# Row ids first, weights after the eighth table, later turns, and a feature-major embedding buffer in a DLRM tower

**Trace summary.** How to read it: one execution, slowest core, us unless ns; L and a number is a source line. 1 busy time by engine, 2 the same in 40 slices (tenths; PEclk the granted TensorE clock), 3 DMA queues, 4 the chain that set the end, 5 groups by cost and what they waited for, 6 DMA issues and landing times.

```text
span 167.2 us, 3645 instructions
## 1 busy us (share of the span) xinstructions
PE 109.3 (65%) x1622; PEld 97.5 (58%) x1622; DVE 71.9 (43%) x119; ACT 51.7 (31%) x74; POOL 68.2 (41%) x74
## 2 busy tenths in 40 slices
PE   0259740541110897655968956699979899896792
PEld 0149630431010786535948835499979898786682
DVE  5899730450000699795085991051910005000410
ACT  4355002400001943550084401204444515612210
POOL 1577777777751776572043872404720000000000
PEclk9999996555555579995795975569999999999999
DMA  5726962175210289541000111000110000000000
GB/s 155 186 60 188 262 187 59 51 216 189 63 47 0 61 264 245 149 129 31 0 20 16 51 51 31 20 16 16 50 32 0 4 6 0 4 4 4 0 4 1
DMA packets 5928, 12.00 MB, mean 72 GB/s; under 512 B 1900, under 2 KB 2924, under 8 KB 5912
## 3 DMA queue, kind: packets, MB, share of 16 engines
q1 hardware_dynamic: 3582, 6.79, 14.6%
q0 software_dynamic: 2176, 4.46, 9.7%
q10 hardware_dynamic: 154, 0.51, 1.0%
HBM read 11.75 MB, written 0.00 MB: 70 GB/s over the span
## 4 chain that ended last, share of the span: by engine, by line
PE 42%; another core or an unknown queue 23%; DVE 12%; issue 12%; ACT 7%; DMA 2%; ACTq 1%; SPq 0%; DVEq 0%
PE gram_ps L363 10%; DVE one_hot L529 9%; PE pick_ps L339 5%; PE pick_ps L344 5%; PE mlp_ps L383 5%; PE mlp_ps L423 5%; PE turn_ps L302 4%; DVE table_lo L535 3%; PE mlp_ps L379 3%; DMA table<-tbl 2%; ACT embT L444 2%; ACT table_hi L452 2%; ACT embT L465 1%; PE ids_ps L314 1%
## 5 line engine op out<-in xcount | busy, mean ns | idle before, releaser
L282 POOL DMA_INDIRECT emb<-tbl,row_ids x68 | 67.6, 994 | 53.0 <-PE turn_ps L302 23.8
L529 DVE TENSOR_SCALAR one_hot<-ids_ps,chunk_rows 125x512 fp32r<-125x512 f32 x72 | 48.5, 741 | 13.3 <-PE pick_ps L344 10.8
L444 ACT COPY embT<-turn_ps 128x512 f32<-128x512 f32 (+1 forms) x20 | 20.8, 1041 | 36.5 <-remote 25.3
L557 DVE STREAM_TRANSPOSE pairs<-gram_ps 128x128 f32<-128x128 f32 (+1 forms) x28 | 8.7, 312 | 41.2 <-PE gram_ps L363 40.4
L363 PE MATMUL gram_ps<-embT 128*27 128x27 f32 x1024 | 17.9, 202 | 11.9 <-issue 11.7
L535 DVE TENSOR_TENSOR table_lo<-table,table_hi 125x1024 fp32r<-125x1024 f32 x10 | 12.2, 1217 | 30.2 <-ACT table_hi L452 20.1
L302 PE MATMUL turn_ps<-ident,emb 128*128 128x128 f32 x68 | 13.7, 327 | 16.3 <-ACT embT L444 12.8
L363 PEld LDWEIGHTS gram_ps<-embT 128*27 128x27 f32 x1024 | 14.0, 113 | 16.5 <-issue 15.2
L339 PE MATMUL pick_ps<-one_hot,table_hi 125*128 125x256 f32 x112 | 23.1, 338 | 0.2 <-issue 0.2
L344 PE MATMUL pick_ps<-one_hot,table_lo 125*128 125x256 f32 x112 | 21.0, 318 | 0.0
L302 PEld LDWEIGHTS turn_ps<-ident,emb 128*128 128x128 f32 x68 | 9.1, 165 | 18.3 <-issue 15.5
(11 more groups left out here) (54 smaller groups left out, 75.0 us busy)
## 6 DMA issues: line engine op xcount, KB each, us to landing
table<-tbl SPq DMA_DIRECT2D x9, 448.0 KB
emb<-tbl,row_ids POOLq DMA_INDIRECT x68
w_sb<-w SPq DMA_DIRECT2D x1, 768.0 KB
w_sb<-w SPq DMA_DIRECT2D x2, 256.0 KB
w_sb<-w SPq DMA_DIRECT2D x1, 512.0 KB
table<-tbl SPq DMA_DIRECT2D x9, 52.0 KB
table<-tbl ACTq DMA_DIRECT2D x1, 448.0 KB
dense_sb<-dense SPq DMA_DIRECT2D x1, 256.0 KB
```

Of the source, the lines that this page charges most:

```text
L282: pool.indirect_dma_start(emb[:, x % EMB_RING, f - f0], None, tables[f - 1], bass.IndirectOffsetOnAxis(ap=row_ids[:, t, f - 1:f], axis=0)) ...
L444: nc.scalar.copy(embT[:, t * P:(t + 1) * P, f0:f1].rearrange("p b f -> p f b"), turn_ps[:, 0:(f1 - f0) * P].rearrange("p (f b) -> p f b", ...
L529: last = nc.vector.tensor_scalar(one_hot[0:PR, k % HOT_RING, c], ids_ps[j % 2][0:PR], chunk_rows[0:PR, at:at + 1], None, ALU.is_equal)
```

**Old kernel.**

- median of three executions: 168.68 us (167.46 to 168.98)
- the profiled execution: 168.95 us, span 167.2 us
- mean granted TensorE clock: 0.825
- busy: PE, VectorE, GpSimd, ScalarE: 109.3, 71.9, 68.2, 51.7 us

**Computes.**

```python
e = jnp.stack([tbl_0[ids[:, 0]], ..., tbl_25[ids[:, 25]]], axis=1)
combined = jnp.concatenate([dense[:, None, :], e], axis=1)          # 512 x 27 x 128
pairs = jnp.einsum('bfd,bgd->bfg', combined, combined)[:, iu, ju]   # 351 pairs
h = jnp.concatenate([dense, pairs, dense], axis=1)                  # 512 x 607
h = jnp.maximum(h @ W_top1 + b_top1, 0.0)                           # 512
h = jnp.maximum(h @ W_top2 + b_top2, 0.0)                           # 256
y = h @ W_top3                                                      # 1
```

**Modification.**

`row_ids` is loaded ahead of `col_ids`, and the first table moves from ScalarE's DMA queue to SyncE's. The five weight loads become eight: the small one goes out behind the second table, the other seven behind the eighth table, each once a further one-hot half is made. `embT` changes from 27 features of one sample side by side to 512 samples of one feature side by side, and `denseT`, its separate copy of the dense feature, goes. The turns stand later in the lists of steps, the picks earlier.

```diff
@@ -83,7 +83,8 @@
 NFOLDS = len(FOLDS)
 KC = 3
 KROWS = KC * P
-WEIGHT_LOADS = 5
+WEIGHT_LOADS = 8
+WEIGHTS_AFTER = 7
 H1 = 512
 H2 = 256
 N1 = H1 // P
@@ -112,23 +113,23 @@
 
 
 PE_ORDER = """
-    ids0 ids1 dense ids2 turn0 pick0a pick0b turn1 ids3 pick1a turn2 pick1b ids4 turn3 pick2a turn4 pick2b
-    ids5 pick3a turn5 pick3b turn6 ids6 gram0 pick4a gram1 pick4b ids7 turn7 gram2 gram3 turn8 pick5a turn9
-    pick5b gram4 ids8 gram5 cols0 gram6 turn10 gram7 first0 pick6a first1 turn11 first2 pick6b turn12 first3
-    pick7a cols1 pick7b turn13 second0 pick8a turn14 second1 pick8b turn15 third0 gram8 first4 gram9 first5
-    gram10 first6 gram11 first7 turn16 second2 cols2 second3 turn17 third1 turn18 first8 turn19 first9 gram12
-    first10 gram13 first11 gram14 second4 gram15 second5 third2 taildense cols3 tailfirst0 tailfirst1
+    ids0 ids1 dense ids2 pick0a turn0 pick0b ids3 pick1a turn1 pick1b turn2 ids4 pick2a turn3 pick2b ids5
+    turn4 pick3a pick3b turn5 ids6 gram0 pick4a gram1 pick4b ids7 gram2 turn6 gram3 pick5a turn7 pick5b ids8
+    turn8 pick6a cols0 pick6b first0 turn9 first1 gram4 first2 gram5 first3 gram6 turn10 gram7 turn11 pick7a
+    turn12 second0 cols1 pick7b second1 pick8a turn13 third0 pick8b first4 turn14 first5 gram8 first6 gram9
+    first7 gram10 turn15 gram11 second2 turn16 second3 cols2 third1 turn17 first8 first9 first10 first11
+    turn18 second4 turn19 second5 gram12 third2 gram13 taildense gram14 gram15 cols3 tailfirst0 tailfirst1
     tailfirst2 second6 second7 third3
 """.split()
 ACT_ORDER = """
-    split0 split1 dense turn0 split2 pick0 turn1 split3 turn2 split4 pick1 split5 turn3 turn4 split6 pick2
-    split7 turn5 pick3 turn6 split8 turn7 split9 pick4 turn8 turn9 pick5 cols0 turn10 first0 turn11 pick6
-    turn12 first1 cols1 pick7 turn13 second0 turn14 second1 pick8 third0 turn15 first2 first3 turn16 second2
-    cols2 second3 turn17 third1 turn18 turn19 first4 first5 second4 second5 third2 cols3 first6 second6 third3
+    split0 split1 dense turn0 split2 pick0 split3 turn1 split4 pick1 turn2 split5 split6 turn3 pick2 turn4
+    split7 pick3 turn5 split8 pick4 split9 turn6 turn7 pick5 turn8 cols0 pick6 turn9 first0 first1 turn10
+    turn11 turn12 second0 cols1 pick7 second1 turn13 third0 pick8 turn14 first2 first3 turn15 second2 turn16
+    second3 cols2 third1 turn17 first4 first5 turn18 second4 turn19 second5 third2 cols3 first6 second6 third3
 """.split()
 DVE_ORDER = """
     hot0 hot1 rest0 hot2 rest1 hot3 rest2 hot4 rest3 hot5 rest4 hot6 rest5 hot7 rest6 hot8 rest7 hot9 hot10
-    hot11 weights hot12 rest8 fold0 hot13 rest9 hot14 hot15 fold1 hot16 hot17 fold2 fold3 tailfirst tailsecond
+    hot11 hot12 rest8 hot13 fold0 hot14 weights hot15 rest9 hot16 hot17 fold1 fold2 fold3 tailfirst tailsecond
 """.split()
 
 
@@ -159,8 +160,7 @@
         chunk_rows = sb("chunk_rows", [P, CHUNKS], F32)
         dense_sb = sb("dense_sb", [P, TILES, EMB], F32)
         emb = sb("emb", [P, EMB_RING, TURN, EMB], F32)
-        embT = sb("embT", [P, BATCH, FEATS], F32)
-        denseT = sb("denseT", [P, BATCH], F32)
+        embT = sb("embT", [P, FEATS, BATCH], F32)
         ident = sb("ident", [P, P], F32)
         ones = sb("ones", [P, P], F32)
         table = sb("table", [P, TABLE_RING, CHUNKS, EMB], F32)
@@ -247,22 +247,24 @@
 
         @block.sync
         def _(sp):
-            weight_loads = [
-                (w1_sb[:, 0], w1[0:EMB]),
-                (w1_sb[:, 1], w1[EMB + KROWS:]),
-                (w1_sb[:, 2:], w1[EMB:EMB + KROWS].rearrange("(c p) n -> p c n", p=P)),
-                (w2_sb[:], w2.rearrange("(c p) n -> p c n", p=P)),
-                (small_sb[:], small)]
+            w1_rows = [w1[0:EMB], w1[EMB + KROWS:]] + [w1[EMB + c * P:EMB + (c + 1) * P] for c in range(KC)]
+            weight_loads = [(w1_sb[:, n], rows) for n, rows in enumerate(w1_rows)]
+            for c in range(0, N1, 2):
+                weight_loads.append((w2_sb[:, c:c + 2], w2[c * P:(c + 2) * P].rearrange("(c p) n -> p c n", p=P)))
+            sp.dma_start(row_ids[:], ids_rows).then_inc(row_ids_in, 16)
             sp.dma_start(col_ids[:], ids_cols).then_inc(col_ids_in, 16)
-            sp.dma_start(row_ids[:], ids_rows).then_inc(row_ids_in, 16)
-            for x in range(1, NLOADS):
+            for x in range(NLOADS):
                 if x >= TABLE_RING:
                     sp.wait_ge(lo_set, x - TABLE_RING + 1)
                 load_table(sp, x)
                 if x == 1:
                     sp.dma_start(dense_sb[:], dense).then_inc(dense_in, 16)
-                if 3 <= x < 3 + len(weight_loads):
-                    sp.dma_start(*weight_loads[x - 3]).then_inc(weights_in, 16)
+                    sp.dma_start(small_sb[:], small).then_inc(weights_in, 16)
+                if x == SPLIT_SLOTS - 1:
+
+                    for n, load in enumerate(weight_loads):
+                        sp.wait_ge(hot_set, WEIGHTS_AFTER + n)
+                        sp.dma_start(*load).then_inc(weights_in, 16)
 
             sp.wait_ge(y_out, TILES)
             sp.dma_start(out, y_sb[:]).then_inc(out_stored, 16)
@@ -293,7 +295,7 @@
                 _, f0, f1 = TURNS[x]
                 pe.wait_ge(rows_in[x], 16 * (f1 - f0))
                 if x == 0:
-                    pe.wait_ge(dense_out, 2)
+                    pe.wait_ge(dense_out, 1)
                 else:
                     pe.wait_ge(turned_out, x)
                 if cols_made:
@@ -361,7 +363,7 @@
                     for q in range(QUADS):
                         b = t * P + q * GROUPS + g
                         mm = pe.matmul(gram_ps[q * SLOTS:q * SLOTS + FEATS, half, at:at + FEATS],
-                                       embT[:, b], embT[:, b], start=True, stop=True, tile_position=(0, q * SLOTS))
+                                       embT[:, :, b], embT[:, :, b], start=True, stop=True, tile_position=(0, q * SLOTS))
                 if quarter == 3:
                     mm.then_inc(gram_done, 1)
 
@@ -376,7 +378,7 @@
                         pe.wait_ge(y_out, t)
                 dst = layer1_bank(t, block_of)
                 at = slice(block_of * P, (block_of + 1) * P)
-                pe.matmul(dst, w1_dense[:, at], denseT[:, t * P:(t + 1) * P], start=True, stop=False)
+                pe.matmul(dst, w1_dense[:, at], embT[:, 0, t * P:(t + 1) * P], start=True, stop=False)
                 if block_of == 0:
                     pe.wait_ge(cols_out, t + 1)
                 for c in range(KC):
@@ -390,7 +392,7 @@
                 pe.wait_ge(hot_set, HALVES * NJOBS)
                 pe.wait_ge(picked_out, NJOBS)
                 for n in range(N1):
-                    pe.matmul(layer1_bank(TAIL, n), w1_dense[:, n * P:(n + 1) * P], denseT[:, TAIL * P:],
+                    pe.matmul(layer1_bank(TAIL, n), w1_dense[:, n * P:(n + 1) * P], embT[:, 0, TAIL * P:],
                               start=True, stop=False)
 
             def tail_layer1(c):
@@ -437,11 +439,10 @@
 
         @block.scalar
         def _(act):
-            load_table(act, 0)
             def turn(x):
                 t, f0, f1 = TURNS[x]
                 act.wait_ge(turned, x + 1)
-                nc.scalar.copy(embT[:, t * P:(t + 1) * P, f0:f1].rearrange("p b f -> p f b"),
+                nc.scalar.copy(embT[:, f0:f1, t * P:(t + 1) * P],
                                turn_ps[:, 0:(f1 - f0) * P].rearrange("p (f b) -> p f b", f=f1 - f0)
                                ).then_inc(turned_out, 1)
 
@@ -453,8 +454,7 @@
 
             def move_dense():
                 act.wait_ge(dense_turned, 1)
-                nc.scalar.copy(denseT[:], turn_ps[:]).then_inc(dense_out, 1)
-                nc.scalar.copy(embT[:, :, 0], turn_ps[:]).then_inc(dense_out, 1)
+                nc.scalar.copy(embT[:, 0], turn_ps[:]).then_inc(dense_out, 1)
 
             def pick(j):
                 job_tables, c0 = JOBS[j]
@@ -462,7 +462,7 @@
                 for n, count in table_runs(job_tables):
                     f0 = job_tables[n] + 1
                     src = pick_bank[j][:, n * JOB_COLS:(n + count) * JOB_COLS]
-                    last = nc.scalar.copy(embT[:, c0:c0 + JOB_COLS, f0:f0 + count].rearrange("p b f -> p f b"),
+                    last = nc.scalar.copy(embT[:, f0:f0 + count, c0:c0 + JOB_COLS],
                                           src.rearrange("p (f b) -> p f b", f=count))
                 last.then_inc(picked_out, 1)
```

**After the run.** Change in run time: +4.1%.

The changed kernel takes 177.90 us in the median of ten executions (174.82 to 180.52), against 169.16 us for ten of the kernel before. Its ratio to before is 1.041, with a 95% interval of 1.035 to 1.048: slower. (The ratio leaves out executions in which the chip was disturbed, so it is smaller than the quotient of the two medians.) The profiled execution took 180.36 us, with a span of 178.6.

What follows compares the result with a forecast made beforehand. Until 54 us unnamed waits (34.0 us), not arithmetic or bytes, were taken to bound the kernel, then mostly TensorE: 168.7 - 24 (stall) - 4 (copies) + 4 (gram products) = about 145 us, range 130 to 165 us.

Steps and rivals of the forecast that it cites:

- The stall of 34.0 us in the first 54 us: Three unnamed waits before ScalarE copies (9.13, 3.02, 21.88 us); about 24 us were to go once weights load later.
- the forecast of 145 us: Whole kernel: 168.7 - 24 (stall) - 4 (copies) + 4 (gram products) = about 145 us.
- ScalarE's contiguous copies are half as long: ScalarE's layout copies: contiguous dense copy 0.59 us against strided 1.18; 4 us gained on the chain, dense copy included.
- the 16 us forecast: ScalarE's copies of turns and picks: 0.6 us saved on each of 27, only a handful in the chain.
- The 27 full-width copies of that sum: ScalarE's copies of turns and picks, counted as 27 at full width, each 0.6 us shorter.
- Strided reads of the products double at most: TensorE's 1024 gram products, 17.9 us before, read values 2 KB apart; half of a doubling on the path costs 4 us.
- 4 us of shorter copies: ScalarE's copies in the chain, dense copy included, were to save 4 us.
- Later, paced weights cost nothing by themselves: Weights leave the first 54 us, paced by one-hot halves when less else is moving; no cost in the sum.
- The strongest way to the other side: Stall belongs to tables and gathers and stays, strided reads double gram products: 182 us; slower by over 1% had chance 0.16.
- a net 14 us for the layout: In the 182 us case, doubled gram products add 17.9 us, less 4 us of shorter ScalarE copies.
- The chance of 0.16: Whole kernel: chance given to its becoming slower by over 1%; faster by over 1% had 0.77.

**Why the prediction was wrong.**

The change made the kernel slower by 4.1% (3.5 to 4.8%), and the main cause is the new layout of the turned features. The 1024 small products of the pairs read, for weights and moving side, 27 values that now lie 2048 bytes apart. A quarter of a tile, 64 products, takes 1.75 us in place of 0.67 before, both at a granted clock of 1.00. With the layout of before put back in the changed kernel the ratio fell from 1.041 to 1.010; in a changed kernel whose weights no longer hold tables back, putting it back took the ratio from 1.024 to 0.990. So the layout costs 3.1 to 3.4%, some 5 to 6 us, net of what ScalarE's shorter copies give. The second cause is the paced weights: SyncE issues in order, so the ninth table stood behind seven weight loads that each wait for a one-hot half. With the weights behind the tenth table the ratio was 1.024 and ScalarE's longest wait for a table fell from 19.0 to 3.2 us: 1.7%, about 3 us (2.0% when both kernels had the old layout).

Step by step:

- *The stall of 34.0 us in the first 54 us goes, to about 24 us, because the weights leave it.* Wrong, and this is the step on which the forecast of 145 us stood. After the change 30.8 us of such pieces remained up to 60 us, and the two longest were over before the first layer weight was issued at 52.59 us. In the changed kernel with the weights behind the tenth table, issued from 64.1 us on, 32.8 us remained, all of it over by 45.4 us. The stall hangs instead, at least in part, on how far the row gathers run ahead: the kernel of before, run with three buffers of gathered rows in place of seven and all loads as they were, had 16.7 us of it and took 162.51 us in place of 171.66. The prediction had read a cause from an order in time, as it said itself (the 768 KB load was issued just inside the longest piece), and had not looked for a load of like size without a stall: in the kernel of before 512 KB of weights were issued at 58 us, and no such piece followed until 119 us.
- *ScalarE's contiguous copies are half as long.* Right in kind: the dense copy is 0.59 us in place of 1.18. In size the gain was cut down by the layout itself. The full copies of turns took 1194 ns on average before, 830 after the change, and 588 with four unused columns behind each feature. So ScalarE's busy time fell from 51.7 to 44.9 us and not by the 16 us forecast; with the unused columns it was 36.9. (The 27 full-width copies of that sum were 23 and 6 of half the width, which changes it little.)
- *Strided reads of the products double at most, and half of that, 4 us, is on the path; it cancels against 4 us of shorter copies.* Mis-sized: a quarter became 2.6 times as long, not twice, the copies gave less, and the net of the layout was a loss of 5 to 6 us, not nothing. A part stayed hidden, since TensorE had stood idle for 11.9 us ahead of these products before, and for 4.2 us after.
- *Later, paced weights cost nothing by themselves.* The prediction gave them no price. They held the ninth table back for about 3 us of the time.
- *The strongest way to the other side*, 182 us: a stall that stays and products that double. Both of its conditions came true, and the kernel took 177.90 us. That the two times lie so near is partly luck: this path had a net 14 us for the layout, where 5 to 6 were measured, and no price for the held-back table. The chance of 0.16 for a slower kernel was too low: no row spoke against either condition.

The new order and the earlier row ids did no harm: with the layout and the place of the weights undone, the rest of the change ran at 0.990 of before (0.984 to 0.996).

The mechanism behind the stall stays open. That three buffers of gathered rows in place of seven shorten it is shown, in one kernel and at these two sizes. The traces show two things in it: other engines start long after the recorded end of the TensorE step they wait for, and in the kernel of before TensorE itself made single products 2.1 to 2.8 us apart from 36 to 50 us, with nothing recorded that it waited for. What in the gathers does this was not tried. Why gathers later in the kernel, after 60 us, hold up far less is open too.

**What to carry to other kernels.**

A layout that makes the writer's side contiguous moves the stride to the reader: price both, on the reader's own rows, and don't lay out a buffer so that a product's operands step by 2048 bytes when four spare columns avoid two thirds of the cost, as here. A load that waits for a signal holds back every load behind it on the same engine, here the ninth table until 82.2 us, so put paced loads behind the last urgent one. When a chain shows long pieces with no named releaser, vary what is in flight during them before crediting a change with removing them.

**What the runs showed of the hardware.**

The distance of 2048 bytes costs other engines too. While the products read with it, VectorE's one-hot steps took 5.1 us for four in place of 2.7, and ScalarE's layer-1 activations averaged 724 ns in place of 367. Two of these, beside such products from 136.65 us on, took 1.58 us; an activation of layer 2 at 121.81 us, beside none, took 0.37. With four unused columns behind each feature, 2064 bytes between the values, the activations were back at 365 ns and a one-hot step at 741 ns on average, as before. The Trainium skill, page "SBUF — State Buffer", section "SBUF: two separate sides", says that TensorE's, ScalarE's and VectorE's own ports never wait on anyone. The traces differ for this access pattern, since changing the distance alone took the slowdown away, and the measurement decides; where in the memory these engines wait is not shown.

At 2064 bytes 64 products took 1.03 us, against 0.67 for values side by side, and at 2048 bytes 1.75. The Trainium skill, on the same page, "SBUF — State Buffer", section "Door 1: The DMA port swizzle (why `[64,N]` ≈ `[32,N]`)", says that consecutive accesses to one 16-byte line run at full speed and that each access to a new line pays a penalty. The first step, 0.36 us, agrees with that in kind; the second, 0.72 us, was measured at these two distances only.

In the early stretch the recorded end of a TensorE step lies far ahead of the start of what waits for it. In the changed kernel the last product of a pick is recorded as done at 17.7 us, and the ScalarE copy that waits for it began at 38.72 us, 18.8 us after ScalarE was free. Whether the product really ended late or the word of it came late is not shown. With three buffers of gathered rows in place of seven, the pieces of the chain with no named releaser shrank from 34.0 to 16.7 us in the kernel of before.
